# Which PSUM bank each side stage of a one-core scan kernel takes, and what frees a mask's bank

## The chip, the cores and the metric

The kernel runs on one core of a Trainium2 chip. The metric is the device time of one execution in microseconds (us), lower is better. The engines are TensorE (PE in the profile, its weight loads PEld), VectorE (DVE), ScalarE (ACT), GpSimd (POOL) and SyncE (SP, which issues the DMAs). Each runs its own instructions in order, and they meet at semaphores.

## The reference

The input x is 4 batches of 1024 tokens of 128 features, in 32-bit floats. Two blocks follow each other, each as x = x + norm(block(norm(x))).

The first block is a selective state-space layer: an RMS norm, a projection to 512 columns (half x_s, half gate z), a causal convolution of four taps over time with a SiLU, a projection to the coefficients B, C and a step size dt, then for each of 256 channels and 16 states the recurrence

```python
h = exp(dt * A) * h + dt * B * xc        # along time, per channel and state
y = sum over the 16 states of h * C
y = (y + xc * D) * silu(z)               # the gate
out = residual + y @ W_out.T
```

The second block picks one of nine small two-layer paths per token:

```python
xm = three-tap mix of x over time
h  = xm @ W1[p] + b1[p]                  # nine paths, 32 wide each
scores = tanh(xm @ Wo1 + bo1) @ Wo2 + bo2
out = layernorm(x + (h @ W2[p] + b2[p]) of the path p with the highest score)
```

The kernel computes all nine hidden layers, multiplies them by a mask made from the one-hot choice, and then does one product with all of W2.

## The kernel before

**Chunks and units.** The 4096 tokens are 8 chunks of 512. One step of the main loop works on the scan of one chunk, in 16 units, one for each state. In a unit TensorE spreads a state's B over 128 partitions (`spread`, L1339, into one of two banks `b_ps`), VectorE multiplies it by dx for both halves of the channels (L1031, into `bu_ps` and in place in `b_ps`) and runs two scans (L1039), ScalarE makes the decays two units ahead (L792), GpSimd multiplies the scanned h by C (`prod`, L620), and TensorE adds the products up over the states in two further banks (`add_up`, L1347). The spread of unit u+2 waits in TensorE's unit u until VectorE has scanned unit u, since it goes to that unit's bank. The product of unit u is added up in unit u+2.

**Side stages.** Beside the scan of chunk n a step does the pieces of other chunks: the layer's front for chunk n+1 (a_..., zx0 to zx3, wx, ld), the output projection and norms of chunk n-1 (c1_...), the mix, scores and first two hidden layers of chunk n-2 (mix, c2_o1, c2_score, w1_0, w1_1), and the masks and second product of chunk n-3 (w1_2, c2_ohT, mask_0 to mask_2, w2a, w2b). A table `PLAN` (L212) says behind which unit each engine does which piece. The last of the eight scan steps has a table of its own, `LAST` (L305), in which chunks 4, 5 and 6 are worked off beside the scan of chunk 7: "mask_0@5" is the first mask of chunk 5. What is left then follows in the order of `TAIL` (L320), in halves of a chunk.

**The path of the masks.** For a chunk and each group j of three paths: TensorE makes the hidden layer (w1_j, L1306), ScalarE copies it with its bias to `hsb` (L774). VectorE makes the one-hot choice (c2_oh, L992 to L1001), TensorE transposes it (c2_ohT, L1323), ScalarE copies it to `ohT` (L768), TensorE spreads it to the rows of the group (mask_j, L1315), ScalarE copies that to `msb` (L782), GpSimd multiplies `hsb` by `msb` into `hm` (hm_j, L607). When all three are there TensorE does the second product (w2a, w2b, L1334), and VectorE adds the residual (c2_zstats, which begins with z2 at L1006). The copy of a hidden layer to `hsb` of the next chunk waits until hm_j of this chunk has been done.

**The banks of the side stages.** All results of side stages on TensorE go to three banks, `w_banks` 0 to 2. `W_BANK_OF` (L347) deals them out in turns, in the order of `PLAN`. Before a piece writes to a bank, `take` (L1192) waits for the piece that had it before: each call names the semaphore that says when its own result has been read. For mask_j that is `c2_hm`, GpSimd's product, though ScalarE's copy is what reads the bank. TensorE works in order, so a piece that waits for its bank holds up everything behind it, the spreads and the adding up too. The tail has its own table of banks, `TAIL_BANK`, which the change leaves alone; its first pieces still wait for the last user of a bank in the last step.

TensorE's order in the last step, by unit:

```python
LAST["pe"] = ["mix@5", "w1_2@4", "c2_o1@5 c2_ohT@4", "c1_wout@6", "mask_0@4 c2_score@5", "mask_1@4 mask_2@4", "w1_0@5",
              "w1_1@5 c2_ohT@5", "w1_2@5", "w2a@4", "w2b@4", "c1_tr@6 mask_0@5", "mask_1@5 mask_2@5", "skip@7", "w2a@5",
              "w2b@5"]
```

ScalarE's there: mask_0@4 in unit 5, mask_1@4 and mask_2@4 in 6, c1_n@6 and w1_0@5 in 7, w1_1@5 and c2_ohT@5 in 8, w1_2@5 in 9, c1_xf@6 in 11, c1_xfT@6 and mask_0@5 in 12, mask_1@5 and mask_2@5 in 13. GpSimd's: hm_0@4 in unit 5, hm_1@4 in 6, hm_2@4 in 8, c2_rs@4, hm_0@5 and hm_1@5 in 12, hm_2@5 in 13, c2_gb@4 in 14, each behind that unit's product. VectorE's: c1_rr@6 in 5, c2_oh@5 in 6, c1_xstats@6 in 9, c2_zstats@4 (z2@4) in 12.

Of the kernel before, what the change touches and what calls it, by code (L numbers as in the profile page):

```python
# [44 lines left out]
W_BANKS = 3  # L45
# [7 lines left out]
def build(nc, x, g, W_in, W_out, conv_w, conv_b, W_x, W_dt, b_dt, A_log, D, mixk, W1, b1, W2, b2,  # L53
# [4 lines left out]
    with ExitStack() as ctx:  # L58
# [133 lines left out]
        def wait(eng, name, n, k=None):  # L192

            per = PER.get(name, 1)
            value = n * per + (per if k is None else k)
            if value > 0:
                eng.wait_ge(s[name], value)
# [9 lines left out]
        def twait(eng, name, count):  # L207

            if count > 0:
                eng.wait_ge(s[name], count)  # L210

        PLAN = {  # L212
            "pe": [
                ["zx0a", "w1_2"],
                ["zx0b"],
                ["zx1a", "c2_ohT"],
                ["c1_wout"],
                ["zx1b", "mask_0"],
                ["zx2", "zx3", "mask_1"],
                ["a_tr", "mask_2"],  # L220
# [121 lines left out]
        WIN_BANKS = -(-(TAPS * HALVES + HALVES) // NT)  # L342
        setup_banks = y_ps + [bu_ps] + b_ps

        IN_W = ("a_tr zx0a zx1a zx2 zx3 wx ld c1_wout c1_tr mix c2_o1 c2_score c2_ohT w1_0 w1_1 w1_2 mask_0 mask_1 mask_2"
                " w2a").split()
        W_BANK_OF = {name: i % W_BANKS for i, name in enumerate(p for row in PLAN["pe"] for p in row if p in IN_W)}  # L347

        all_banks = w_banks + b_ps + [bu_ps] + y_ps
        Y_BANKS = (len(all_banks) - 2, len(all_banks) - 1)  # L350
        W = {name: all_banks[i] for name, i in W_BANK_OF.items()}

# [817 lines left out]
        def _(pe):  # L1170
# [21 lines left out]
            def take(piece_, name, n, k=None):  # L1192

                bank = W_BANK_OF[piece_]
                if bank in freed:
                    wait(pe, *freed[bank])
                freed[bank] = (name, n, k)
# [112 lines left out]
            def mask(j):  # L1310

                def piece_(n, par):
                    wait(pe, "c2_ohT", n)
                    take(f"mask_{j}", "c2_hm", n, j + 1)
                    nc.tensor.matmul(W[f"mask_{j}"][0:GR, :], spread9[:, j, :, :].rearrange("p a b -> p (a b)"), ohT[:, :],  # L1315
                                     start=True, stop=True).then_inc(s["c2_mask"], 1)
                return piece_
# [182 lines left out]
```

## Time and profile before

| | |
|---|---|
| median of 3 runs | 614.56 us (614.56 to 616.09) |
| the profiled execution, its own time | 614.55 us |
| its span, first to last instruction | 612.7 us |
| VectorE busy | 548.3 us, 89% of the span |
| TensorE, GpSimd, ScalarE busy | 499.6, 477.8 and 370.1 us |
| mean granted clock of TensorE | 0.951 of full speed |

The span is 1.85 us shorter than the execution's own time. The granted clock is a share of TensorE's full 2.4 GHz: 0.50 is the lower of its two levels, 1.2 GHz. A row of a timeline gives the start in us from the span's start, the duration of the merged instructions, the engine, the source line, the operation with output and input, and in brackets the idle time of the engine before it with what ended it. "issue" means that the profile shows nothing that the engine waited for. A row merges instructions that follow each other, and since matmuls overlap, their rows do too; a matmul in 32-bit floats is two records.

### The profile page before, as it was taken

What the parts mean: (1) busy time and instruction counts of PE and PEld (TensorE: products, weight loads), DVE (VectorE), ACT (ScalarE), POOL (GpSimd) and SP (SyncE); (2) the same over time, 40 slices, a digit from 0 to 9 for tenths busy, and PEclk for the clock granted to TensorE, in tenths of its full rate; (3) what the DMA queues carried; (4) which work ended last, traced back from release to release, by engine and by line L of the source; (5) the groups of instructions that cost most, each with busy time, mean ns of one, the idle gap of its engine ahead of it and who ended that gap; (6) DMA issues with size and microseconds to landing.
All of it is one profiled execution on the core that took longest, in us unless ns stands there. A gap on an engine that the chain in (4) does not pass through costs nothing. (4 is left out here: it accounts for less than half of the span.)

```text
span 612.7 us, 6428 instructions
## 1 busy us (share of the span) xinstructions
PE 499.6 (82%) x1536; PEld 237.0 (39%) x1536; DVE 548.3 (89%) x1018; ACT 370.1 (60%) x639; POOL 477.8 (78%) x452
## 2 busy tenths in 40 slices
PE   2738787986798799979988999889997988689592
PEld 2303332432243244444444444344434433245461
DVE  4029999999999999999999999999999999893856
ACT  3464485285727675678468746966586755351463
POOL 4136889678878996889999998899799978777713
PEclk9968899998999899989999999999999998799797
DMA  3050224112410231112220231222122322000000
GB/s 76 17 173 36 70 72 137 69 35 73 130 75 36 71 132 60 48 71 98 75 87 37 68 103 59 81 88 78 43 87 71 87 68 87 35 0 1 18 27 26
DMA packets 27588, 41.41 MB, mean 68 GB/s; under 512 B 5718, under 2 KB 19232, under 8 KB 27552
## 3 DMA queue, kind: packets, MB, share of 16 engines
q1 hardware_dynamic: 27552, 41.02, 20.7%
q8 instruction: 12, 0.20, 0.1%
q14 instruction: 24, 0.20, 0.1%
HBM read 38.65 MB, written 2.36 MB: 67 GB/s over the span
## 5 line engine op out<-in xcount | busy, mean ns | idle before, releaser
L620 POOL TENSOR_TENSOR prod<-h,csb 128x1024 f32<-128x1024 f32 x128 | 301.7, 2359 | 55.3 <-issue 27.8
L1353 PE MATMUL y_ps<-prod,ident 128*128 128x512 f32 x512 | 247.1, 607 | 2.1 <-DVE yg L965 1.5
L792 ACT ACTIVATE decay<-dt,nega 128x512 f32<-128x512 f32 x256 | 166.9, 711 | 14.3 <-DVE h L1039 14.2
L1353 PEld LDWEIGHTS y_ps<-prod,ident 128*128 128x128 f32 x512 | 99.1, 195 | 85.4 <-issue 78.1
L1031 DVE TENSOR_TENSOR bu_ps<-b_ps,dx 128x512 f32<-128x512 f32 x128 | 86.5, 676 | 22.6 <-POOL dx L564 19.6
L1031 DVE TENSOR_TENSOR b_ps<-b_ps,dx 128x512 f32<-128x512 f32 x128 | 88.0, 688 | 0.5 <-POOL dx L564 0.5
L1344 PE MATMUL b_ps<-S,sel 99*128 99x512 bf16 x128 | 51.0, 400 | 41.9 <-DVE h L1039 41.7
L1039 DVE TENSOR_TENSOR_SCAN h<-decay,carry,bu_ps 128x512 f32<-128x512 f32 x64 | 81.3, 1270 | 0.0
L1039 DVE TENSOR_TENSOR_SCAN h<-decay,carry,b_ps 128x512 f32<-128x512 f32 x64 | 80.2, 1253 | 0.0
L1039 DVE TENSOR_TENSOR_SCAN h<-decay,bu_ps 128x512 f32<-128x512 f32 x64 | 77.4, 1210 | 0.0
L1039 DVE TENSOR_TENSOR_SCAN h<-decay,b_ps 128x512 f32<-128x512 f32 x64 | 76.4, 1194 | 0.0
L1225 PE MATMUL w_ps<-xT,winT 128*128 128x512 f32 x128 | 66.0, 645 | 1.8 <-DVE oh L1001 1.1
L703 ACT ACTIVATE xc<-w_ps,cb 128x512 f32<-128x512 f32 x16 | 11.0, 687 | 63.0 <-PE w_ps L1225 62.9
L1344 PEld LDWEIGHTS b_ps<-S,sel 99*128 99x128 bf16 x128 | 12.5, 98 | 89.3 <-DVE h L1039 76.3
L1225 PEld LDWEIGHTS w_ps<-xT,winT 128*128 128x128 f32 x128 | 26.6, 210 | 35.5 <-issue 35.2
L774 ACT ACTIVATE hsb<-w_ps,b1c 99x512 f32<-99x512 f32 x18 | 12.4, 687 | 42.0 <-PE w_ps L1306 42.0
L574 POOL TENSOR_TENSOR rs<-ve,mhalf 128x4 f32<-128x4 f32 x26 | 27.0, 1037 | 2.2
L635 POOL TENSOR_TENSOR trs<-tve,mhalf 128x2 f32<-128x2 f32 x12 | 9.0, 754 | 23.5 <-DVE tve L1063 23.5
L1334 PE MATMUL w_ps<-w,hm 99*128 99x128 f32 x144 | 19.8, 290 | 7.1 <-POOL hm L607 7.1
L607 POOL TENSOR_TENSOR hm<-hsb,msb 99x512 f32<-99x512 f32 x18 | 22.8, 1268 | 3.1 <-ACT msb L782 1.3
L1334 PEld LDWEIGHTS w_ps<-w,hm 99*128 99x128 f32 x144 | 18.7, 202 | 14.6 <-POOL hm L607 11.2
L1306 PE MATMUL w_ps<-xm,w 128*99 128x512 f32 x36 | 20.2, 643 | 4.8 <-POOL hm L607 4.8
(186 smaller groups left out, 668.8 us busy)
## 6 DMA issues: line engine op xcount, KB each, us to landing
csb<-c_rows SPq DMA_DIRECT2D x64, 512.0 KB, 3.7
xa<-in_L_attn_x_dram SPq DMA_DIRECT2D x8, 256.0 KB, 5.3
xres<-in_L_attn_x_dram SPq DMA_DIRECT2D x8, 256.0 KB, 5.1
out_dram<-ob SPq DMA_DIRECT2D x6, 256.0 KB, 2.5
out_dram<-ob SPq DMA_DIRECT2D x4, 128.0 KB, 1.8
win_n<-in_L_attn_W_in_dram SPq DMA_DIRECT2D x1, 256.0 KB, 3.1
c_rows<-coef SPq DMA_DIRECT2D x8, 32.0 KB, 1.6
w<-in_L_ffn_W_dram SPq DMA_DIRECT2D x3, 48.0 KB
```

The source lines that it names most:

```text
L574: nc.gpsimd.tensor_tensor(rs[:, i, :], ve[:, i, :], mhalf[:, 0, :], ALU.pow).then_inc(s[sem_rs], 1)
L607: nc.gpsimd.tensor_tensor(hm[:, j, :], hsb[:, j, :], msb[:, j, :], ALU.mult).then_inc(s["c2_hm"], 1)
L620: last = nc.gpsimd.tensor_tensor(prod[:, u % RING, :, :], h[:, u % RING, :, :], cbc, ALU.mult)
L774: nc.scalar.activation(hsb[:, j, :], W[f"w1_{j}"][0:GR, :], ACT.Identity, bias=b1c[:, j:j + 1])\
L792: nc.scalar.activation(decay[:, place, i, :], dt[:, par, i, :], ACT.Exp, scale=nega[:, i, u:u + 1]).then_inc(s["decay_ready"], 1)
L1031: nc.vector.tensor_tensor(bu[i][:, :], b[:, :], dx[:, par, i, :], ALU.mult).then_inc(s["bu_ready"], 1)
L1039: nc.vector.tensor_tensor_scan(h[:, u % RING, i, :], decay[:, u % RING, i, :], bu[i][:, :], start, ALU.mult, ALU.add).then_inc(s["scanned" ...
L1225: last = nc.tensor.matmul(dst, winT[:, k * TAPS + t, :], xT[:, par, t:t + T], start=(t == 0), stop=(t == TAPS - 1))
L1306: nc.tensor.matmul(W[f"w1_{j}"][0:GR, :], w1[:, PG * j:PG * (j + 1), :].rearrange("p a b -> p (a b)"), xm[:, par, :], start=True, stop=Tru ...
L1334: last = nc.tensor.matmul(tok("w2a")[:, t, :], hm[:, j, t * 128:(t + 1) * 128], w2[:, j, :], start=(j == 0), stop=(j == GROUPS - 1))
L1344: nc.tensor.matmul(b_ps[u % B_BANKS][:, :], sel[:, u, :], S[:, par, :], start=True, stop=True)\
L1353: last = nc.tensor.matmul(y_ps[i][:, :], ident[:, :], prod[:, u % RING, i, :], start=(u == 0), stop=(u == NS - 1))
```

## The change

The three banks are no longer dealt out in turns but read from a table that names a bank for each of the twenty pieces. And mask_j says that its bank is free when ScalarE has copied it (`c2_msb`), no longer when GpSimd has multiplied the copy (`c2_hm`).

```diff
         WIN_BANKS = -(-(TAPS * HALVES + HALVES) // NT)
         setup_banks = y_ps + [bu_ps] + b_ps
 
-        IN_W = ("a_tr zx0a zx1a zx2 zx3 wx ld c1_wout c1_tr mix c2_o1 c2_score c2_ohT w1_0 w1_1 w1_2 mask_0 mask_1 mask_2"
-                " w2a").split()
-        W_BANK_OF = {name: i % W_BANKS for i, name in enumerate(p for row in PLAN["pe"] for p in row if p in IN_W)}
+        W_BANK_OF = dict(w1_2=0, zx0a=2, zx1a=1, c2_ohT=0, c1_wout=2, mask_0=0, zx2=1, zx3=2, mask_1=0, a_tr=1, mask_2=2,
+                         wx=0, w2a=0, ld=1, c1_tr=2, mix=2, c2_o1=1, w1_0=2, c2_score=1, w1_1=2)
 
...
                 def piece_(n, par):
                     wait(pe, "c2_ohT", n)
-                    take(f"mask_{j}", "c2_hm", n, j + 1)
+                    take(f"mask_{j}", "c2_msb", n, j + 1)
```

In the last step this gives the banks as follows; in brackets stands whose result had the bank before.

| piece | bank before | bank after |
|---|---|---|
| mask_1@4 | 2 (mask_0@4) | 0 (mask_0@4) |
| mask_2@4 | 1 (c1_wout@6) | 2 (c1_wout@6) |
| w1_0@5 | 2 (mask_1@4) | 2 (mask_2@4) |
| w1_1@5 | 1 (mask_2@4) | 2 (w1_0@5) |
| c2_ohT@5 | 0 (c2_score@5) | 0 (mask_1@4) |
| w1_2@5 | 1 (w1_1@5) | 0 (c2_ohT@5) |
| w2a@4 | 0 (c2_ohT@5) | 0 (w1_2@5) |
| c1_tr@6 | 2 (w1_0@5) | 2 (w1_1@5) |
| mask_0@5 | 2 (c1_tr@6) | 0 (w2a@4) |
| mask_1@5 | 2 (mask_0@5) | 0 (mask_0@5) |
| mask_2@5 | 1 (w1_2@5) | 2 (c1_tr@6) |
| w2a@5 | 0 (w2a@4) | 0 (mask_1@5) |

In the steps before it, zx0a waited for VectorE's one-hot of the step (c2_score's bank) and now waits for ScalarE's copy of w1_1; mask_0 waited for the copy of zx1 and now has c2_ohT's bank; mask_1 and wx waited for hm_0 and hm_1 and now for the copies of mask_0 and mask_1. zx2 now waits for the copy of zx1, w2a for that of wx, mix for that of c1_tr, w1_1 for that of w1_0.

## Rows read from the trace of the kernel before

**Rows 1.** Busy time by stretch (stretch, length, busy us, clock, DMA).

```profile
...
41.60:527.60 486.00, 416.18 (x1215) 188.50 (x1216) 483.15 (x786) 313.90 (x522) 418.35 (x363) 0.97 0.23 77
527.60:534.10 6.50, 6.50 (x15) 2.57 (x14) 3.71 (x6) 2.64 (x5) 3.50 (x6) 0.62 0.00 0
534.10:553.70 19.60, 17.65 (x68) 9.43 (x67) 19.53 (x29) 10.67 (x21) 14.97 (x12) 1.00 0.00 1
```

**Rows 2.** Waits of VectorE (us in total, times, longest).

```profile
...
DVE bu_ps L1031 <- PE b_ps L1344: 2.8, 2, 2.2
```

**Rows 3.** Timeline of TensorE, last step, units 7 to 9 (start, us, what).

```profile
...
520.03 1.88 PE L1353 MATMUL y_ps<-prod,ident 128*128 128x512 f32 x4
526.75 2.00 PE L1306 MATMUL w_ps<-xm,w 128*99 128x512 f32 x2 [4.83 <-POOL hm L607]
...
529.20 0.61 PE L1344 MATMUL b_ps<-S,sel 99*128 99x512 bf16 x1
...
533.64 0.38 PE L1344 MATMUL b_ps<-S,sel 99*128 99x512 bf16 x1
```

**Rows 4.** Timeline of GpSimd, last step, the mask products and last product.

```profile
...
525.34 1.26 POOL L607 TENSOR_TENSOR hm<-hsb,msb 99x512 f32<-99x512 f32 x1
...
545.69 1.26 POOL L607 TENSOR_TENSOR hm<-hsb,msb 99x512 f32<-99x512 f32 x1
548.25 1.27 POOL L607 TENSOR_TENSOR hm<-hsb,msb 99x512 f32<-99x512 f32 x1 [1.30 <-issue]
...
551.79 1.27 POOL L607 TENSOR_TENSOR hm<-hsb,msb 99x512 f32<-99x512 f32 x1
...
557.90 2.35 POOL L620 TENSOR_TENSOR prod<-h,csb 128x1024 f32<-128x1024 f32 x1
```

**Rows 5.** Timeline of VectorE, last step, units 10 to 13.

```profile
...
529.84 0.70 DVE L1031 TENSOR_TENSOR bu_ps<-b_ps,dx 128x512 f32<-128x512 f32 x1 [2.22 <-PE b_ps L1344]
...
534.06 0.70 DVE L1031 TENSOR_TENSOR bu_ps<-b_ps,dx 128x512 f32<-128x512 f32 x1 [0.57 <-PE b_ps L1344]
...
541.16 0.66 DVE L1006 TENSOR_TENSOR z<-w_ps,xf 128x512 f32<-128x512 f32 x1
...
545.42 1.26 DVE L1039 TENSOR_TENSOR_SCAN h<-decay,carry,b_ps 128x512 f32<-128x512 f32 x1
```

**Rows 6.** Timeline of ScalarE, last step, unit 7.

```profile
...
520.01 0.69 ACT L774 ACTIVATE hsb<-w_ps,b1c 99x512 f32<-99x512 f32 x1 [0.98 <-PE w_ps L1306]
```

**Rows 7.** Timeline of TensorE, last step, units 11 to 14, and the tail.

```profile
...
543.50 0.39 PE L1315 MATMUL w_ps<-ohT,spread 9*99 9x512 bf16 x1 [0.78 <-ACT xfT L744]
...
547.10 0.60 PE L1315 MATMUL w_ps<-ohT,spread 9*99 9x512 bf16 x2 [1.17 <-POOL hm L607]
547.63 0.39 PE L1344 MATMUL b_ps<-S,sel 99*128 99x512 bf16 x1
...
553.12 1.60 PE L1334 MATMUL w_ps<-w,hm 99*128 99x128 f32 x12
...
564.14 1.98 PE L1353 MATMUL y_ps<-prod,ident 128*128 128x512 f32 x4
```

**Rows 8.** Groups by line and shape: the copies of the masks.

```profile
...
L782 ACT ACTIVATE msb<-w_ps 99x512 f32<-99x512 f32 x18 | 10.5, 594 | 11.2 <-PE w_ps L1315 11.2
```

**Rows 9.** Waits of all engines: TensorE before a spread.

```profile
...
PE b_ps L1344 <- DVE h L1039: 41.7, 32, 5.6
```

**Rows 10.** Timeline of TensorE at the start, first chunk.

```profile
...
24.77 1.88 PE L1235 MATMUL w_ps<-xT,winT 128*128 128x512 f32 x4
30.19 0.63 PE L1213 MATMUL w_ps<-ident,xr 128*128 128x128 f32 x4 [3.54 <-ACT zs L715]
```

**Rows 11.** Stretches at the lower clock, as in group 1.

```profile
...
31.00:34.00 3.00, 3.00 (x4) 0.58 (x2) 0.00 (x0) 0.55 (x2) 0.00 (x0) 0.50 0.00 0
573.80:583.60 9.80, 6.64 (x23) 5.47 (x24) 6.02 (x27) 5.40 (x16) 8.02 (x14) 0.50 0.05 14
```

**Rows 12.** Chain that ended last, its longest piece (start, us, what).

```profile
...
581.21 5.20 PE w_ps L1397 x18
```

## The prediction

> **What bounds the kernel now.** I began with the page's busy times and then cut the span into stretches [rows 1]. From 41.6 to 527.6 us VectorE is busy for 483.15 of 486.00 us: the first seven scan steps and most of the eighth run at VectorE's pace, and nothing that TensorE gets earlier there can shorten them. Then comes a stretch of 6.5 us in which VectorE works only 3.71, then 19.6 us in which it is full again (19.53), and then the tail of 59 us, in which the engines hand work to and fro. So the time that a change of banks can win lies in three places: before VectorE's first scan, in the hole at 527.6, and in how early the tail's chain starts. The waits of VectorE say what the hole is: twice it waited for a spread on TensorE, 2.8 us together [rows 2].
>
> In the timelines both are there with their cause. In unit 7 of the last step TensorE ends its adding up at 521.91 (520.03 + 1.88) and then stands for 4.83 us before w1_1@5 [rows 3], until GpSimd's hm_2@4 is done at 526.60 (525.34 + 1.26) [rows 4]: mask_2@4 had bank 1, and its bank is free only after that product. Behind w1_1@5 stand c2_ohT@5 and the spread of unit 10, which starts at 529.20 [rows 3]; VectorE has waited 2.22 us when it starts that unit at 529.84, and waits another 0.57 for the next spread, at 533.64 [rows 3, 5].
>
> The same pattern comes again in unit 12. mask_1@5 starts at 547.10, released by hm_0@5, which ended at 546.95 (545.69 + 1.26) [rows 4, 7]. Behind it the last spread (unit 15) starts at 547.63, though VectorE's scan of unit 13, for which it must wait anyhow, had ended at 546.68 (545.42 + 1.26) [rows 5, 7]. From there TensorE works almost without a pause to w2a@5 at 553.12 and on into the tail, so its lateness of 0.95 us is passed on. And because mask_1@5 was late, GpSimd stood 1.30 us before hm_1@5 [rows 4].
>
> **The change, part by part.** *The hole.* After the change w1_1@5 has bank 2 behind w1_0@5, whose copy ended at 520.70 (520.01 + 0.69) [rows 6], before TensorE is free at 521.91. The copy of w1_0@5 will not be later than now, since what stands before it on ScalarE is earlier or the same. So the 4.83 us go whole, and the spread of unit 10 could start at 529.20 - 4.83 = 524.37. VectorE can use it from 527.62 (529.84 - 2.22) [rows 5], 3.2 us later. That leaves no wait there, and none for the next spread, which was late (533.64) only because TensorE was still working off what the 4.83 us had held up, and which is now bound by the scan two units back. Gain: 2.22 + 0.57 = **2.79 us** for everything that VectorE does from unit 10 on.
>
> *The lateness in unit 12.* mask_1@5 now waits for ScalarE's copy of mask_0@5, and mask_0@5 itself for z2@4 on VectorE, a wait that is new. z2@4 ended at 541.82 (541.16 + 0.66) and moves to 539.03 with the 2.79. TensorE, which without the hole is about five us ahead of now, will stand before mask_0@5 until then. Behind it are the spread of unit 14, one adding up (1.88 by the row of its kind), mask_1@5 and mask_2@5. The spread then starts near 539.5; VectorE wants it after the scan of unit 13, at 543.89 (546.68 - 2.79), so the new wait has 4.4 us of cover there. If z2 came later, the spread would be late, but so would VectorE, which does z2 itself before unit 13. mask_1@5 then comes at about 541.8, its copy (0.59 each) [rows 8] ends near 542.9, and GpSimd needs it after hm_0@5 at 544.16 (546.95 - 2.79): 1.3 us of cover. TensorE is done with all this near 542.3, before the scan of unit 13 has ended. So the last spread starts right behind the scan, some 0.05 us, and the 0.95 becomes 0.05. Gain: **0.90 us** more for TensorE, 3.69 in all.
>
> *Does GpSimd follow?* w2a@5 starts at 553.12, and hm_2@5 ended at 553.06 (551.79 + 1.27) [rows 4, 7]: both its reasons ended together. TensorE's side moves by 3.69. GpSimd's moves by the 2.79 and by the 1.30 us before hm_1@5, by 4.09 in all, since msb_1 is there in time. So TensorE decides, with 0.34 us to spare (553.12 - 553.06 + 0.40). The last product ended at 560.25 (557.90 + 2.35) and moves by 4.09; the last adding up, at 564.14, is held by TensorE's order and not by it [rows 4, 7]. After that the tail is unchanged, its banks too, and I move it as a whole. If msb_1 came too late for GpSimd by x, w2a@5 would come later by x less 0.34.
>
> *The other waits.* In the steps before the last, TensorE stood before spreads 41.7 us in 32 waits on VectorE's scans, the longest 5.6 [rows 9]: there it is ahead of VectorE, and VectorE's 483.15 of 486.00 [rows 1] says that the removed waits (zx0a, mask_0, mask_1, wx) cost nothing and give nothing. The added ones (zx2 behind the copy of zx1, wx's bank before w2a, mix behind the copy of c1_tr, w1_1 behind that of w1_0) wait for ScalarE's copies of about 0.6 to 0.7 us [rows 6, 8] of a thing that TensorE made earlier; what waits behind them is a spread, and VectorE wants that a whole unit later (unit 10 to unit 11, without the wait between, 534.06 - 0.57 - 529.84 = 3.65 us [rows 5]). I take nothing for them; bounds: no gain from below, and above one copy for each of the five neighbours that share a bank in the last step, 5 x 0.65 = 3.2 us, if TensorE had no slack at all. At the start zx2 and zx3 run from 24.77 to 26.65 and a_tr then waits until 30.19 for ScalarE's silu of z [rows 10]. With the new wait zx2 starts one copy (0.69) later at most and is still done some three us before it is needed: nothing.
>
> *A rule against the change.* Of the five pairs that follow each other in one bank (mask_2@4 and w1_0@5, w1_0@5 and w1_1@5, c2_ohT@5 and w1_2@5, w1_2@5 and w2a@4, mask_0@5 and mask_1@5) the turns had three. The Trainium skill (Perfetto Trace Analysis, Matmuls) asks for the opposite: independent groups of matmuls should rotate through the PSUM banks, so that emptying one overlaps the next group. By it the five copies would be exposed and the gain would shrink to about 0.5 us. The row of 4.83 us, spent in rotation behind a bank that had long been read, speaks for the table here.
>
> **Sum.** 614.55 - 2.22 - 0.57 - 0.90 = 610.86: **610.9 us**, against the profiled execution's own 614.55, which is the median of the runs (614.56). 0.3% is 1.84 us, about what a measurement of this kernel can tell from no change.
>
> **The rivals.**
> - *Only the hole goes.* The wait for z2@4, or ScalarE's order, keeps TensorE as late in unit 13 as now. Then 614.55 - 2.79 = 611.8. Against it: TensorE's cover above. Chance 0.13, a part of it with still less.
> - *The copies between neighbours in a bank take it back*, as worked out: 3.69 - 3.2, so 614.1, or the waits put down to hm have another cause and the change does little. For it: TensorE is busy 17.65 of 19.6 us after the hole [rows 1]. Against it: of the five, three lie where TensorE was ahead. Chance 0.14.
> - *More than that.* At the start wx runs at the lower clock (0.50 from 31 to 34 us, TensorE busy for all 3.00) [rows 11], after TensorE stood 3.54 us [rows 10]. If the later zx2 shortens that pause and the clock stays up, half of the 3.00 us is won too: 610.86 - 1.50 = 609.4. Chance 0.05.
> - *Slower: the tail's clock.* From 573.8 to 583.6 TensorE has half its clock in the tail too, and part of the longest piece of the chain, 5.20 us of mixes from 581.21, runs so [rows 11, 12]. The tail's start moves against the moments at which the clock changes. If the clock stayed low through the next 11 us of matmuls too, they would cost about 5.5 us more: 616.4. It decides from 3.7 us lost, so from 7.4 us of matmuls at half clock beyond those of now. Against it: in this trace the clock rose while such a run of matmuls was going on. Chance 0.06.
>
> **How the numbers follow.** The forecast of 610.9 has 0.62, by itself 609.9 to 611.8. Faster by over 0.3% (under 612.7) are the forecast, the larger gain and the first rival: 0.80. Within 0.3%: 0.14. Slower by over 0.3%: 0.06. The range reaches from the larger gain, 609.4, and the 0.40 by which GpSimd moves further than TensorE (4.09 less 3.69), so from 609.0, to 612.9, where the first rival with part of its gain lost ends; the two last of the cases near or above the old time, 0.20, lie outside.
>
> **What the profile after should show.** Right: w1_1@5 in unit 7 of the last step follows the adding up without a wait; VectorE has no wait for a spread (2.8 us before); GpSimd has no gap before hm_1@5; mask_0@5 waits about 1.5 us for z2; the last spread starts within 0.1 us of its scan; w2a@5 begins near 549.4 and the last adding up near 560.5; the time up to 527 and the length of the tail from w2a@5 on are as before. Wrong: a new gap of VectorE before a spread in any step, a gap of GpSimd before hm_1@5 or hm_2@5 that holds w2a@5, or a tail of another length, which would be the clock's doing or that of VectorE and GpSimd falling on each other at other places.

## The result, and the profile after

The changed kernel takes 610.3 us (median of 15 executions, 608.28 to 613.73) against 614.4 (15, 612.5 to 616.09): a ratio of 0.9939, interval 0.9924 to 0.9954. That is faster, by 4.1 us in the medians.

The profiled execution of the changed kernel took 608.28 us (span 606.4), the fastest of its 15, so part of its lead is luck. To see which part, every profile below is cut at two instructions: the start of VectorE's first multiplication of a scan (its row is the first of the VectorE fence below), and the start of w2a@5 on TensorE [rows 7], with which the tail begins.

| kernel and profile | to the first product | from there to w2a@5 | w2a@5 to the end | span |
|---|---|---|---|---|
| before | 41.60 | 511.52 | 59.58 | 612.7 |
| before_2 | 41.23 | 511.42 | 59.45 | 612.1 |
| changed | 39.23 | 507.52 | 59.65 | 606.4 |
| again | 41.04 | 507.50 | 59.56 | 608.1 |
| again_2 | 39.38 | 507.44 | 59.68 | 606.5 |
| mask_only | 41.29 | 510.18 | 60.03 | 611.5 |
| mask_only_2 | 41.37 | 509.06 | 59.37 | 609.8 |
| mask_only_filled | 41.49 | 510.19 | 60.02 | 611.7 |
| table_only | 41.44 | 515.01 | 59.45 | 615.9 |
| mask0_late | 41.25 | 508.50 | 59.35 | 609.1 |
| mask0_late_2 | 39.29 | 510.09 | 60.02 | 609.4 |
| start_banks | 40.75 | 509.22 | 59.83 | 609.8 |
| filled | 41.36 | 507.44 | 59.60 | 608.4 |
| skip_early | 41.70 | 507.09 | 60.01 | 608.8 |

In all three profiles of the changed kernel the middle part is 4.0 us shorter (511.52 to 507.50), and the tail is the same to 0.1 us. The first part differs between profiles of one kernel, and that is the 2.4 us by which the first profile looks better than it should.

VectorE in the changed kernel (start, us, what): its first product, the end of the norm's statistics and unit 10 of the last step, z2@4, the scan of unit 13, and z2@5.

```profile
39.23 0.70 DVE L1030 TENSOR_TENSOR bu_ps<-b_ps,dx 128x512 f32<-128x512 f32 x1 [17.36 <-POOL dx L563]
...
524.01 0.85 DVE L929 BATCH_NORM_STATS2 st<-x 128x6 f32<-128x128 f32 x4
524.89 0.38 DVE L934 BATCH_NORM_AGGREGATE mv<-st 128x2 f32<-128x6 f32 x4
525.18 0.67 DVE L1030 TENSOR_TENSOR bu_ps<-b_ps,dx 128x512 f32<-128x512 f32 x1
...
535.80 0.66 DVE L1005 TENSOR_TENSOR z<-w_ps,xf 128x512 f32<-128x512 f32 x1
...
540.06 1.25 DVE L1038 TENSOR_TENSOR_SCAN h<-decay,carry,b_ps 128x512 f32<-128x512 f32 x1
...
551.35 0.69 DVE L1005 TENSOR_TENSOR z<-w_ps,xf 128x512 f32<-128x512 f32 x1 [2.96 <-PE w_ps L1333]
```

The multiplication of unit 10 starts at 525.18, even 0.09 before the instruction ahead of it has ended (524.89 + 0.38), where before it had waited 2.22 us [rows 5]. No wait for a spread is left [rows 2].

TensorE in the changed kernel, units 7 to 9 and then 12 to the tail:

```profile
517.30 1.88 PE L1352 MATMUL y_ps<-prod,ident 128*128 128x512 f32 x4
519.02 1.02 PE L1305 MATMUL w_ps<-xm,w 128*99 128x512 f32 x2
...
520.61 0.39 PE L1343 MATMUL b_ps<-S,sel 99*128 99x512 bf16 x1 [0.25 <-DVE h L1038]
...
524.15 0.39 PE L1343 MATMUL b_ps<-S,sel 99*128 99x512 bf16 x1 [0.57 <-DVE h L1038]
...
536.61 0.39 PE L1314 MATMUL w_ps<-ohT,spread 9*99 9x512 bf16 x1 [1.66 <-DVE z L1005]
...
538.96 0.63 PE L1314 MATMUL w_ps<-ohT,spread 9*99 9x512 bf16 x2
541.37 0.39 PE L1343 MATMUL b_ps<-S,sel 99*128 99x512 bf16 x1 [1.78 <-DVE h L1038]
...
546.75 1.50 PE L1333 MATMUL w_ps<-w,hm 99*128 99x128 f32 x12
...
557.67 1.98 PE L1352 MATMUL y_ps<-prod,ident 128*128 128x512 f32 x4
```

w1_1@5 follows the adding up without a pause; before it stood 4.83 us [rows 3]. The spreads now wait for VectorE instead of VectorE for them. mask_0@5 waits for z2@4, the wait that is new. mask_1@5 and mask_2@5 run together (x2, 538.96), and the last spread waits for the scan of unit 13, which ends at 540.06 + 1.25 = 541.31: it is 0.06 us behind it, where it was 0.95 behind [rows 5, 7].

GpSimd in the changed kernel, the products of the masks of chunk 5 and the last product:

```profile
540.33 2.49 POOL L606 TENSOR_TENSOR hm<-hsb,msb 99x512 f32<-99x512 f32 x2
...
545.08 1.27 POOL L606 TENSOR_TENSOR hm<-hsb,msb 99x512 f32<-99x512 f32 x1
...
551.18 2.35 POOL L619 TENSOR_TENSOR prod<-h,csb 128x1024 f32<-128x1024 f32 x1
```

hm_0@5 and hm_1@5 are one row now: the gap of 1.30 between them [rows 4] is gone.

### The profile page after: what moved, and what is told of

It reads as the page before. It is cut to its first block, busy times and chain, and to the rows that moved or that the text cites. A ratio compares the mean times of both kernels' runs of the same rounds, so it can differ in the third digit from the quotient of the medians.

```text
span 606.4 us, 6430 instructions
## 1 busy us (share of the span) xinstructions
PE 494.6 (82%) x1536; PEld 233.9 (39%) x1536; DVE 548.1 (90%) x1018; ACT 369.7 (61%) x639; POOL 477.5 (79%) x452
## 4 chain that ended last, share of the span: by engine, by line
DVE 41%; issue 28%; PE 14%; ACT 9%; POOL 4%; SPq 3%; DVEq 1%; DMA 0%; ACTq 0%; POOLq 0%
DVE h L1038 21%; DVE bu_ps L1030 9%; PE y_ps L1352 5%; DVE st L929 3%; ACT decay L791 3%; SPq L436 2%; PE w_ps L1224 2%; POOL prod L619 2%; DVE yg L964 1%; DVE b_ps L1030 1%; ACT L791 1%; PE w_ps L1396 1%; DVE mv L934 1%; DVE rr L972 1%; ACT xr L659 1%
## 5 line engine op out<-in xcount | busy, mean ns | idle before, releaser
L1224 PE MATMUL w_ps<-xT,winT 128*128 128x512 f32 x128 | 64.2, 630 | 0.8 <-ACT xT L693 0.8
L659 ACT ACTIVATE xf<-x,nb,rs 128x128 f32<-128x128 f32 x28 | 11.5, 482 | 20.7 <-POOL nb L575 20.7
L1333 PE MATMUL w_ps<-w,hm 99*128 99x128 f32 x144 | 18.4, 278 | 4.2 <-POOL hm L606 4.2
```

Source lines behind the costliest of these rows:

```text
L659: last = nc.scalar.activation(dst[:, t, :], src[:, t, :], ACT.Identity, bias=nb[:, i, t:t + 1], scale=root[:, t:t + 1])
L1224: last = nc.tensor.matmul(dst, winT[:, k * TAPS + t, :], xT[:, par, t:t + T], start=(t == 0), stop=(t == TAPS - 1))
L1333: last = nc.tensor.matmul(tok("w2a")[:, t, :], hm[:, j, t * 128:(t + 1) * 128], w2[:, j, :], start=(j == 0), stop=(j == GROUPS - 1))
```

## The experiments

Every kernel was timed against the kernel before in rounds on the same chip, save before_2, which was run once.

**The changed kernel again, twice, and the kernel before again.** No edit.

> The changed kernel once more, to see whether what its profile won ahead of VectorE's first scan (41.60 us before, 39.23 after) comes back. Theory A (the gain lies in the last step; the start is the clock's chance): about 3.9 us under the kernel before over the rounds, ratio 0.9937; the profile's last step as in the first profile of it, the first scan's start anywhere from 39 to 42 us. Theory B (the later zx2 shortens TensorE's pause, so the clock stays up and the start itself is 1.5 to 2.4 us shorter): the first scan starts near 39.2 us again, with wx at full clock.

> The changed kernel a third time, for a direct comparison with the two others of this call and for a third profile. Theory A: median 610.2, w2a@5 507.5 us after VectorE's first product. Theory C: if this profile falls on an execution over 610.5 us, it shows a stretch of half clock between 541 and 548 us, as the kernels with a longer pause had it, or a half clock in the scan steps.

> The kernel before, once more, for a second profile of its start and its last step. Theory A: the hole of unit 10 and the late last spread are there with the same numbers (waits of 2.2 and 0.6 us, last spread 0.95 us behind its scan), w2a@5 starts 511.5 us after VectorE's first product, and the tail is 59.6 us; only the start differs, by TensorE's clock in its first 35 us (first product between 39 and 42 us). Theory B (the start of the kernel before is longer for a reason of its own): first product near 41.6 again with wx at 3.5 us.

*again*: 610.17 us, ratio 0.9927 (0.9902 to 0.9953). *again_2*: 609.61, 0.9935 (0.9913 to 0.9957). The middle part came out at 507.50 and 507.44, as in the first profile. In *again* the first product was at 41.04, so the change does not by itself shorten the start. The difference lies in a_tr and wx, the two rows that follow: wx ends 1.81 us later in *again*. TensorE at the start, first in *again*, then in the first profile of the changed kernel:

```profile
29.56 1.04 PE L1212 MATMUL w_ps<-ident,xr 128*128 128x128 f32 x4 [2.43 <-ACT zs L714]
30.40 3.20 PE L1244 MATMUL w_ps<-xc,wxT 128*99 128x512 f32 x4
```

```profile
29.44 0.63 PE L1212 MATMUL w_ps<-ident,xr 128*128 128x128 f32 x4 [3.06 <-ACT zs L714]
29.91 1.88 PE L1244 MATMUL w_ps<-xc,wxT 128*99 128x512 f32 x4
```

wx takes 1.88 us in the first profile of the changed kernel, at the full clock, and 3.20 in *again*, where most of it runs at half. The early start came in three of eight profiles with the new table's start (changed, again_2, mask0_late_2) and in none of five with the old one; that settles nothing about its odds.

*before_2*, 614.72 us, is as long as the first profile, but the hole is smaller: 1.26 and 0.41 us. VectorE in it, with a wait in an earlier step, and TensorE's w1_1@5:

```profile
277.37 0.69 DVE L1006 TENSOR_TENSOR z<-w_ps,xf 128x512 f32<-128x512 f32 x1 [0.79 <-PE w_ps L1334]
...
529.53 0.70 DVE L1031 TENSOR_TENSOR bu_ps<-b_ps,dx 128x512 f32<-128x512 f32 x1 [1.26 <-PE b_ps L1344]
...
533.59 0.70 DVE L1031 TENSOR_TENSOR bu_ps<-b_ps,dx 128x512 f32<-128x512 f32 x1 [0.41 <-PE b_ps L1344]
```

```profile
527.41 1.07 PE L1306 MATMUL w_ps<-xm,w 128*99 128x512 f32 x2 [3.50 <-POOL hm L607]
```

w1_1@5 took 1.07 us here and 2.00 in the first profile [rows 3], where it ran at half clock. So of the first profile's hole about one microsecond was the clock's; before_2 lost as much in an earlier step, where VectorE waited for the second product (the row at 277.37). The expectation that the hole has the same numbers missed; the sum to w2a@5 (511.42) is the same by coincidence.

**The release alone.** The kernel before, its turns kept, with one edit.

```diff
-                    take(f"mask_{j}", "c2_hm", n, j + 1)
+                    take(f"mask_{j}", "c2_msb", n, j + 1)
```

> The banks in turns as before; only a mask's bank is free at ScalarE's copy. Theory A: all of the last step's gain, as both long waits were on hm: VectorE has no wait for a spread, the last spread starts within 0.1 us of its scan, w2a@5 about 3.9 us earlier against the start of the scans, ratio 0.9937, no different from the whole change. Theory B: the start is as before (zx2 waits for nothing new), so the ratio is 0.9965 or more. A third, that the table is what matters (w1_1@5 and mask_1@5 out of one another's banks): ratio 0.998 or more.

> The old turns with the mask's bank freed by ScalarE's copy, once more. Its profile had no stall of VectorE in unit 10, and its median was 611.2 and its ratio that of the whole change. Theory A (the release is what wins, and the table adds nothing that a time shows): 611 again, a ratio within 0.3% of the whole change's, w2a@5 near 507.5 to 508.5 us after VectorE's first product of the first step where the clock is full. Rival (the table is worth about 1 us, by the last spread or by mask_0@5): 611.5 to 612, and w2a@5 at 508.5 or later.

611.24 us, 0.9941 (0.9919 to 0.9963), and 611.91, 0.9952 (0.9932 to 0.9971): by the times the release wins all or nearly all of the whole change's gain. Its profiles have no wait for a spread either. But w2a@5 starts 1.6 us (second) and 2.7 us (first) later after the first product than in the changed kernel, not at the 507.5 that the same chain at full clock would give. TensorE in the second, around the last spread:

```profile
540.20 0.63 PE L1315 MATMUL w_ps<-ohT,spread 9*99 9x512 bf16 x2
543.50 0.61 PE L1344 MATMUL b_ps<-S,sel 99*128 99x512 bf16 x1 [2.67 <-DVE h L1039]
543.90 3.26 PE L1353 MATMUL y_ps<-prod,ident 128*128 128x512 f32 x4
```

And its stretches (length, busy us of PE, PEld, DVE, ACT, POOL, clock, DMA):

```profile
540.00:543.25 3.25, 0.83 (x3) 0.16 (x2) 3.25 (x4) 1.89 (x5) 2.94 (x6) 1.00 0.03 5
543.25:546.75 3.50, 3.25 (x5) 1.60 (x6) 3.50 (x5) 0.93 (x3) 3.50 (x3) 0.51 0.00 0
```

The last spread waits for the scan, so the lateness is gone here too. It starts 502.13 us after the first product (543.50 - 41.37), against 502.14 in the changed kernel (541.37 - 39.23): up to there the release alone does all that the whole change does. But the granted clock falls to half just there, and the adding up takes 3.26 us in place of 1.88. The first profile has the same fall, and lost another 1.0 in the step where before_2 lost it.

**The table alone.** The changed kernel with the old release.

```diff
-                    take(f"mask_{j}", "c2_msb", n, j + 1)
+                    take(f"mask_{j}", "c2_hm", n, j + 1)
```

> The new table, but a mask's bank is free only at GpSimd's product, as before. Theory A: slower than before. w1_0@5 now follows mask_2@4 in bank 2 and stands in unit 6 until hm_2@4 (about 526.6 us in the profile of before), with the spread of unit 9 behind it; VectorE waits some 5.2 us at unit 9 and up to 0.6 more, in place of the 2.8 of before; mask_1@5 waits for hm_0@5 as before. 3 us slower, ratio 1.005. Theory that the table by itself is a gain: ratio 0.997 or less.

619.3 us, 1.0077 (1.0051 to 1.0104): slower than before, by 4.4 us against its neighbours on the chip, where 3 had been expected. In its profile, the fastest execution of its six, w2a@5 comes 3.5 us later than before (515.01). In its last step, w1_0@5 and the spread of unit 9 on TensorE, then VectorE's start of that unit:

```profile
526.58 2.00 PE L1305 MATMUL w_ps<-xm,w 128*99 128x512 f32 x2 [7.67 <-POOL hm L606]
528.37 0.63 PE L1343 MATMUL b_ps<-S,sel 99*128 99x512 bf16 x1
```

```profile
529.04 0.70 DVE L1030 TENSOR_TENSOR bu_ps<-b_ps,dx 128x512 f32<-128x512 f32 x1 [6.30 <-PE b_ps L1343]
```

w1_0@5 stands behind mask_2@4 in bank 2 and with it everything that TensorE has to do: one wait of 6.30 us in place of 2.79 in two. A table that puts a piece right behind a mask's bank needs the early release.

The table does one thing more, and with either release. Where before_2 lost its microsecond in an earlier step, its granted clock was 0.54 over 7.5 us; in *table_only* it was 1.00 (columns as in the last stretches above, first before_2, then *table_only*):

```profile
269.00:276.50 7.50, 7.32 (x24) 5.11 (x25) 7.50 (x9) 3.76 (x8) 7.19 (x8) 0.54 0.19 70
```

```profile
269.00:276.50 7.50, 6.56 (x35) 4.21 (x33) 7.50 (x9) 3.27 (x7) 7.19 (x8) 1.00 0.22 70
```

It was 0.54 as well in *mask_only* and *mask_only_filled*, where VectorE then waited 0.74 and 0.78 us for the second product, and 0.77 in the first profile of before and in *mask_only_2*, where it did not wait. In all nine profiles with the new table or its variant it was 1.00. So this fall of the clock goes with the turns, and it cost about 1.0 us in three of the five profiles that have them. Which entry of the table removes it was not tested.

**One mask freed late.** The changed kernel, with mask_0 alone released by GpSimd's product.

```diff
-                    take(f"mask_{j}", "c2_msb", n, j + 1)
+                    take(f"mask_{j}", "c2_hm" if j == 0 else "c2_msb", n, j + 1)
```

> The whole change, but mask_0's bank is free only at hm_0, so mask_1 waits for it as before. Theory A: the hole of VectorE at unit 10 is gone (3.0 us won), but mask_1@5 holds the last spread again, some 0.95 us behind its scan, and GpSimd waits about 1.3 us before hm_1@5; 0.9 to 1.2 us slower than the whole change, ratio to before 0.995. If the lateness of the last spread does not matter for the end: as the whole change, 0.9937.

> The kernel in which mask_0 alone is still freed by GpSimd's product, once more. Its profiled execution lost 1.1 us against the changed kernel's second one, by the last spread that is 0.95 us late, but its median lost 2.8. Theory A (the lateness costs its own length): the median comes out near 611.2, some 1 us over the changed kernel's 610.2. Rival (the longer pauses of TensorE in units 13 and 14 also cost clock, in most executions): 612.5 to 613 again, and a profile of a usual execution shows stretches of half clock after 540 us that the changed kernel does not have, or a longer tail.

612.96 us, 0.9974 (0.9958 to 0.9991), and 613.55, 0.9984 (0.9967 to 1.0000). This brings back the lateness alone: no wait for a spread, but the last spread about 0.95 us behind its scan. In the first profile w2a@5 started at 508.50, which is the expected 1.0 more. The clock fell there too (0.50 from 539.0 to 542.4 us), but ahead of the pause before mask_1@5: one adding up took 3.45 us, the pause shrank to 1.01, and nothing was lost by it. In the second profile w2a@5 was 2.6 later. TensorE there, and the stretches:

```profile
541.77 0.60 PE L1314 MATMUL w_ps<-ohT,spread 9*99 9x512 bf16 x2 [2.69 <-POOL hm L606]
542.31 0.39 PE L1343 MATMUL b_ps<-S,sel 99*128 99x512 bf16 x1
542.53 2.64 PE L1352 MATMUL y_ps<-prod,ident 128*128 128x512 f32 x4
544.97 2.86 PE L1277 MATMUL y_ps<-xc,diag_d 128*128 128x512 f32 x4
```

```profile
540.00:543.50 3.50, 1.73 (x6) 0.92 (x7) 3.50 (x5) 1.30 (x3) 2.13 (x4) 1.00 0.00 0
543.50:547.00 3.50, 3.50 (x6) 1.42 (x5) 3.50 (x5) 1.31 (x4) 3.50 (x3) 0.51 0.00 0
547.00:549.50 2.50, 2.50 (x8) 1.07 (x7) 1.44 (x2) 0.00 (x0) 2.50 (x2) 1.00 0.00 0
```

Two groups of matmuls that take 1.88 us at full clock take 2.64 and 2.86, which accounts for the other 1.6 us. That is the sign that the rival named; whether the pause is its cause is asked below. So one late bank costs its own 1.0 us, and in some executions the clock on top. Both profiled executions were the fastest of their twelve, so what the middle ones lose (2.8 us over *again*) is not seen in a profile.

**Other banks for the start.** The changed kernel with five entries set otherwise.

```diff
-        W_BANK_OF = dict(w1_2=0, zx0a=2, zx1a=1, c2_ohT=0, c1_wout=2, mask_0=0, zx2=1, zx3=2, mask_1=0, a_tr=1, mask_2=2,
+        W_BANK_OF = dict(w1_2=0, zx0a=2, zx1a=1, c2_ohT=0, c1_wout=2, mask_0=0, zx2=0, zx3=1, mask_1=2, a_tr=2, mask_2=1,
```

> The changed kernel with five entries of its table set otherwise, so that the first chunk's wx and a_tr come earlier: zx2 in bank 0, zx3 in 1, a_tr in 2, mask_1 in 2, mask_2 in 1. At the start a_tr then waits for its input alone (ScalarE's norm, done near 26.5 us), and wx for the first half of silu_z, since it no longer has a_tr behind that half in front of it: wx 0.5 us earlier than now where TensorE has its full clock there, and 0.9 where it has half. If the pause of TensorE before wx is what lets its clock fall, wx also takes 1.9 us in place of 3.2 to 3.5, since a_tr now breaks the pause. In the last step mask_2@4 then waits for VectorE's choice c2_oh@5 in unit 6, some 4 us, in a place where TensorE has 3 us before the spread of unit 7 anyhow. Theory A (all that the change gave lies in the last step, and TensorE's time before VectorE's first product counts in full): 0.5 to 0.9 us faster than the changed kernel, so near 609.5; with the clock 608. Rival: the wait of mask_2@4 holds the spreads up and the last step loses 1 us or more: 611 or above.

611.51 us, 0.9948 (0.9932 to 0.9964): no gain over the changed kernel (610.3, 610.17, 609.61), where 609.5 or less was expected. TensorE at its start:

```profile
26.66 0.66 PE L1212 MATMUL w_ps<-ident,xr 128*128 128x128 f32 x4 [1.06 <-ACT xr L659]
29.61 3.71 PE L1244 MATMUL w_ps<-xc,wxT 128*99 128x512 f32 x4 [2.28 <-ACT zs L714]
```

a_tr no longer waits for silu_z and wx starts at 29.61, but at half clock. The pause was broken in two, and the clock was not better for it. The three profiles with the full clock there had even the longer pauses (3.06, 3.08 and 3.16 us against 2.43 in the five others), since TensorE had come to them sooner. The median is the one that the rival gave, but not for its reason: the last spread starts 502.14 us after the first product (542.89 - 40.75), as in the changed kernel, so nothing before it is held up. The time is lost behind it. The clock falls to 0.53 from 543.5 to 547.0 us, and w2a@5 starts at 509.22:

```profile
542.89 0.39 PE L1343 MATMUL b_ps<-S,sel 99*128 99x512 bf16 x1 [1.78 <-DVE h L1038]
543.12 3.03 PE L1352 MATMUL y_ps<-prod,ident 128*128 128x512 f32 x4
```

TensorE had stood 1.78 us before that spread, exactly as long as in the first profile of the changed kernel, where the clock stayed up.

**Filling the pause before the last spread.** Three kernels ask whether that pause makes the clock fall: the changed kernel with the matmul of mask_2@5 issued eight times, the changed kernel with skip@7 moved into the pause, and the release alone with mask_2@5 twelve times.

```diff
-                    nc.tensor.matmul(W[f"mask_{j}"][0:GR, :], spread9[:, j, :, :].rearrange("p a b -> p (a b)"), ohT[:, :],
-                                     start=True, stop=True).then_inc(s["c2_mask"], 1)
+                    for _ in range(8 if (j, n) == (2, 5) else 1):
+                        last = nc.tensor.matmul(W[f"mask_{j}"][0:GR, :], spread9[:, j, :, :].rearrange("p a b -> p (a b)"),
+                                                ohT[:, :], start=True, stop=True)
+                    last.then_inc(s["c2_mask"], 1)
```

```diff
-                   "w1_1@5 c2_ohT@5", "w1_2@5", "w2a@4", "w2b@4", "c1_tr@6 mask_0@5", "mask_1@5 mask_2@5", "skip@7", "w2a@5",
+                   "w1_1@5 c2_ohT@5", "w1_2@5", "w2a@4", "w2b@4", "c1_tr@6 mask_0@5", "mask_1@5 mask_2@5 skip@7", "", "w2a@5",
```

> The changed kernel, in which TensorE issues the matmul of mask_2@5 in the last step eight times instead of once, into the same bank with the same result. At 0.22 us each the seven more take about 1.5 us, and they fall into the 1.8 us for which TensorE stands before the last spread, where nothing waits for it (the copy of mask_2@5 is needed by GpSimd only 5 us later). In the profiles of kernels with a longer pause there (mask_only twice, mask0_late, start_banks) the granted clock fell to 0.50 for about 3 us right after that pause, and w2a@5 began 1.3 to 1.6 us later than in the changed kernel's two profiles, where the clock stayed at 1.00. Theory C (that pause costs the clock in a part of the executions of the changed kernel too): the executions above 610 us become rarer, the median falls from 610.2 to about 609.5, and the profile has a clock of 1.00 from 540 to 556 us. Theory A (the lateness and the hole are all, and the spread of the times is that of the start): the same median as the changed kernel's, within 0.5 us.

> The changed kernel, in which TensorE does skip@7 (two matmuls in 32-bit floats, 1.88 us) behind mask_2@5 in unit 12 instead of behind the last spread in unit 13. It fills the 1.8 us for which TensorE stands before the last spread. w2a@5 could then start 1.7 us earlier by TensorE's order, but GpSimd's hm_2@5 ends 0.35 to 0.40 us before the present w2a@5, so only that is won: w2a@5 at 507.1 to 507.2 us after VectorE's first product instead of 507.5, and 0.3 to 0.4 us in the time. Theory C (the pause costs clock in some executions): 0.5 to 1 us more in the median, as in the run that fills the pause with repeated matmuls. Rival: TensorE now pauses some 1.3 us before w2a@5 instead, the clock falls there, and w2a@5, w2b@5 and the mixes behind them, which all lie on the chain to the end, run at half: the median 611 or above.

> The kernel with the old turns and the mask's bank freed by ScalarE's copy, in which TensorE issues the matmul of mask_2@5 in the last step twelve times instead of once. The eleven more, at 0.22 us each 2.4 us, fill the 2.67 us for which TensorE stood before the last spread in both profiles of that kernel. There the clock fell to 0.50 right after the pause, and w2a@5 started 1.5 us later than in the changed kernel (509.1 us after VectorE's first product in the second profile, 507.5 in the changed one). Theory C (the length of that pause is what the table changes, 2.67 to 1.8 us, and the clock that falls after the longer one is the whole difference between this kernel and the changed one): the clock is 1.00 from 542 to 550 us, w2a@5 starts 507.5 to 507.7 us after the first product, and the time after that product is 567.1 to 567.4 us as in the changed kernel's three profiles (568.4 and 570.2 in the two without filling); the median falls from 611.2 and 611.9 to about 610. Rival (the table is worth its share by the banks' order, or the clock falls for another reason): w2a@5 stays near 509 and the median near 611.5.

*filled*: 610.44 us, 0.9936 (0.9911 to 0.9960), against 609.61 for *again_2*, timed beside it: nothing won. *skip_early*: 610.13, 0.9932 (0.9905 to 0.9959): nothing either. *mask_only_filled*: 610.85, 0.9935 (0.9912 to 0.9957), between the two forecasts, so the profile has to tell; it fell on the slowest of the six executions. TensorE around the last spread in it, and the stretches:

```profile
541.31 3.00 PE L1316 MATMUL w_ps<-ohT,spread 9*99 9x512 bf16 x13
544.61 0.39 PE L1346 MATMUL b_ps<-S,sel 99*128 99x512 bf16 x1 [0.30 <-DVE h L1039]
544.83 2.64 PE L1355 MATMUL y_ps<-prod,ident 128*128 128x512 f32 x4
```

```profile
541.00:545.75 4.75, 4.45 (x18) 2.13 (x18) 4.75 (x8) 2.19 (x6) 4.44 (x7) 1.00 0.01 3
545.75:549.25 3.50, 3.50 (x6) 1.44 (x5) 3.50 (x5) 0.72 (x2) 3.50 (x3) 0.51 0.00 0
```

The pause is filled (0.30 us are left of 2.67), TensorE was busy 4.45 of 4.75 us, and the clock falls all the same; w2a@5 is at 510.19 as in the first profile without filling. Nor does the list from which the theory started hold: of the four profiles that the expectation of *filled* names for a fall right after a longer pause, *start_banks* had no longer pause than the changed kernel, and in *mask0_late* the fall came before the pause. So the theory that the length of this pause costs the clock falls. The matmuls that filled it have 9 rows only; whether fuller ones would have kept the clock up, no run shows.

*skip_early* measures something else. TensorE before w2a@5 in it, and GpSimd:

```profile
543.99 3.60 PE L1352 MATMUL y_ps<-prod,ident 128*128 128x512 f32 x8
548.79 1.60 PE L1333 MATMUL w_ps<-w,hm 99*128 99x128 f32 x12 [1.20 <-POOL hm L606]
```

```profile
547.47 1.26 POOL L606 TENSOR_TENSOR hm<-hsb,msb 99x512 f32<-99x512 f32 x1
```

With TensorE early, w2a@5 waits for hm_2@5 and comes 0.35 us earlier (507.09), as expected; so that was GpSimd's spare time. z2@5 came 0.24 earlier, and its tail was 0.33 longer than again_2's.

## Why the prediction came out as it did

The forecast was 610.9 us, and the median is 610.3. From the first product to w2a@5 the forecast had 3.69 us to win, and 4.02 came (511.52 to 507.50).

**The hole: right in place and cause, 0.2 us too small in size.** The statistics of the norm, which VectorE does just before the hole, start in the first profile of before at:

```profile
526.36 0.84 DVE L930 BATCH_NORM_STATS2 st<-x 128x6 f32<-128x128 f32 x4
```

From there to z2@4 it was 541.16 - 526.36 = 14.80 us and is 535.80 - 524.01 = 11.79: 3.01 won, where the sum had 2.79. The waits were counted whole, but VectorE's instructions overlap by some 0.1 us when nothing keeps them apart (525.18 against 525.27 above), and two stalls lose that twice. What the sum did not see is that about 1 us of this term was half clock at w1_1@5, and so a matter of the execution: the second profile of before has 1.67 in its place. Worked out from that profile, the same sum would have given 614.72 - 1.67 - 0.90 = 612.15. That the profile at hand had its microsecond of half clock inside the hole, and not in an earlier step, was luck. The release alone removes the hole, the table alone makes it 6.30: the cause was what frees a mask's bank, as put. The copies were early too, as argued: w1_0@5's ended at 517.20 + 0.69 = 517.89, a microsecond before TensorE was free at 519.18. ScalarE in the changed kernel:

```profile
517.20 0.69 ACT L773 ACTIVATE hsb<-w_ps,b1c 99x512 f32<-99x512 f32 x1 [4.24 <-PE w_ps L1305]
```

**The lateness: 0.90 predicted, 0.89 measured** (0.95 to 0.06). From z2@4 to w2a@5 it was 11.96 and is 10.95, so 1.01; the last 0.1 is that w2a@5 had been held by hm_2@5 as well [rows 4, 7]. mask0_late brings back that lateness, and in its first profile with it 1.00 us.

**GpSimd: right, with a slip in the sum.** hm_2@5 ends at 545.08 + 1.27 = 546.35, 0.40 us ahead of w2a@5. The prediction says 0.34 to spare, but its own terms, 553.12 - 553.06 + 0.40, give 0.46. skip_early won 0.35 of it.

**The covers: right. The waits in earlier steps: not in every execution.** mask_0@5 waits 1.66 us for z2@4 (1.5 predicted) and nothing is late for it. No step before the last has a new gap in the three profiles. One wait had been left out: ScalarE's copy of w1_2@5 now waits 1.91 us for hm_2@4, since TensorE is early; it cost nothing that the middle part shows. At the start zx2 waited 0.87 us for the copy before it, where at most 0.69 had been worked out. And that a change of banks gives nothing in the steps before the last, as the prediction took from the first profile, does not hold for before_2: it lost about 1.0 us there, by a fall of the clock that no profile with the new table has.

**"The time up to 527 as before": wrong for the first profile**, by 2.37 us. Of these 1.62 are wx at the full clock, 1.88 us against 3.50 in the profile of before; the rest is that a_tr starts earlier, at 29.44 against 30.19 [rows 10]. wx before:

```profile
30.66 3.50 PE L1245 MATMUL w_ps<-xc,wxT 128*99 128x512 f32 x4
```

In *again* it is 0.56. Between the profiled executions of before and of *again*, 614.55 - 610.06 = 4.49 us, 3.01 are the hole, 1.01 the end of the step and 0.56 the start; the tail and the time around the span make the rest, -0.09.

**The rivals.** *Only the hole goes* would have been the kernel mask0_late; it was not what happened. *The copies between neighbours in a bank take it back* falls with the rows of w1_1@5 (519.02, no wait behind w1_0@5 in the same bank) and of the two masks at 538.96: of the 3.2 us worked out for the copies none came. The prediction's count was off there: of its five pairs the turns had one, mask_0@5 and mask_1@5, by the table of banks. The Trainium skill (Perfetto Trace Analysis, Matmuls) asks for independent groups to rotate through the banks, so that emptying one overlaps the next group; the trace after does not bear out a loss by leaving the rotation. *Larger gain by the start's clock* did occur, but not by the mechanism given: the clock was full after the longer pauses, and start_banks shortened them in vain. *Slower by the tail's clock* did not: the tail is 59.56 to 59.68 us in all three profiles.

**Left open.** What makes the clock fall to half between the last mask and w2a@5, in both profiles of the release alone, in its filled form, in mask0_late_2 and start_banks, and in none of the changed kernel's three, *filled* or *skip_early*. It is worth 1.6 to 1.7 us where it comes. The banks' order in the last step by itself makes no difference up to the last spread (502.13 and 502.14). What the table adds to the release can be seen in the clock alone: the changed kernel has no fall in the earlier step, and none behind the last spread in its three profiles. The medians fit that (610.3, 610.17, 609.61 against 611.24, 611.91), though their intervals overlap, and so do the single executions: 6 of 30 of the changed kernel took over 611 us, and 11 of 20 of the release alone, not all on one chip. Why the table should keep the clock up is not shown.

## What to carry to other kernels

Let a buffer's release be signalled by the instruction that reads it, not by the one that uses the copy: on an engine that works in order, a wait for the later one holds up everything queued behind it. Decide bank tables by when the former user's reader is done, and not by how far apart two users stand; a table that is good with the early release cost 4.4 us without it. Cut a profile at two fixed instructions before judging it, since the start alone moved by up to 2.0 us between two executions of one kernel (41.25 and 39.29 in mask0_late).

## What the runs showed of the hardware

TensorE's granted clock moved the same code by more than some edits did. wx took 1.88 us at the full 2.4 GHz and 3.20 to 3.58 where most of it ran at 1.2, with the same table of banks. Between the last mask and w2a@5 the clock was 0.51 for 3.5 us in some executions, and it fell after 4.45 of 4.75 us of work as well as after a pause of 2.67. Over 7.5 us of a middle step it was 0.54 or 0.77 in all five profiles with the old turns and 1.00 in all nine with the new table. A wait that a row puts down to another engine can hide such a fall behind it: the hole was 2.79 us in one execution and 1.67 in another, and 0.93 of that is what w1_1@5 took longer.
